# An adaLN transformer block on one core: the causal mask moves from TensorE into VectorE's row maximum, and the layer normalisations are cut into six pieces and placed anew

**Profile.** How to read it: one execution, slowest core, us unless ns; L and a number is a source line. 1 busy time by engine, 2 the same in 40 slices (tenths; PEclk the granted TensorE clock), 3 DMA queues, 4 the chain that set the end, 5 groups by cost and what they waited for, 6 DMA issues and landing times.

```text
span 800.4 us, 15890 instructions
## 1 busy us (share of the span) xinstructions
PE 737.8 (92%) x4808; PEld 454.9 (57%) x4808; DVE 623.4 (78%) x1180; ACT 592.9 (74%) x1352; POOL 575.5 (72%) x456
## 2 busy tenths in 40 slices
PE   6879989999979999999999898999999899989865
PEld 4345555666536666666646565666646566656422
DVE  3689999999788989897718988897718989886345
ACT  3478888999747889798708888797708889785336
POOL 0698889889677778888727878888737879881204
PEclk8799999999999999999999999999999999999979
DMA  8343444243203222222203222222203222120000
GB/s 308 88 132 80 132 116 123 54 100 87 79 1 80 54 53 61 47 55 54 53 28 80 56 64 47 51 54 54 53 27 80 54 66 56 46 48 1 27 0 27
DMA packets 31877, 53.52 MB, mean 67 GB/s; under 512 B 5296, under 2 KB 8368, under 8 KB 31792
## 3 DMA queue, kind: packets, MB, share of 16 engines
q1 hardware_dynamic: 31792, 52.48, 25.3%
HBM read 16.81 MB, written 2.10 MB: 24 GB/s over the span
## 4 chain that ended last, share of the span: by engine, by line
PE 72%; DVE 13%; ACT 5%; issue 5%; POOL 2%; DMA 2%; DVEq 0%; POOLq 0%; ACTq 0%; SPq 0%
PE t_bank L1084 15%; PE q_bank L1084 13%; PE k_bank L1084 13%; PE ctx_bank L1084 11%; PE s_bank L1084 9%; PE t_bank L1145 6%; DVE pT_split L856 3%; ACT s_bank L647 2%; DMA x_in<-in_xT 2%; DVE h_split L828 1%; DVE prob L848 1%; DVE turned L836 1%; DVE arena L822 1%; PE s_bank L1132 1%; PE t_bank L1110 1%
## 5 line engine op out<-in xcount | busy, mean ns | idle before, releaser
L531 POOL TENSOR_TENSOR rotated<-rotated,turned 128x512 f32<-128x512 f32 x128 | 179.0, 1399 | 10.0
L528 POOL TENSOR_TENSOR rotated<-swapped,cos_sin 128x512 f32<-128x512 f32 x128 | 165.3, 1291 | 8.3 <-DMA swapped<-biased 7.9
L627 ACT ACTIVATE pT_split<-t_bank 128x512 f16<-128x512 f32 (+1 forms) x192 | 94.6, 523 | 58.1 <-PE t_bank L1145 57.9
L647 ACT ACTIVATE s_bank<-s_bank,neg_max 128x512 f32<-128x512 f32 (+3 forms) x256 | 129.0, 507 | 3.7 <-DVE neg_max L863 3.7
L1084 PE MATMUL s_bank<-k_split,q_split 128*128 128x512 f16 (+3 forms) x768 | 126.9, 301 | 0.0
L856 DVE SCALAR_TENSOR_TENSOR pT_split<-t_bank,pT_split 128x512 f16<-128x512 f32 (+1 forms) x192 | 109.0, 594 | 22.3 <-ACT pT_split L627 21.1
L548 POOL TENSOR_TENSOR k_split<-rotated,k_split 128x512 f16<-128x512 f32 x64 | 75.0, 1172 | 67.9 <-ACT k_split L641 67.9
L1084 PE MATMUL ctx_bank<-pT_split,v_split 128*128 128x512 f16 (+3 forms) x768 | 114.8, 299 | 0.0
L1145 PE MATMUL t_bank<-ident,prob 128*128 128x128 f32 x640 | 94.3, 275 | 21.8 <-DVE pT_split L856 10.3
L863 DVE TENSOR_REDUCE neg_max<-s_bank 128x1 f32<-128x512 f32 (+3 forms) x256 | 112.2, 480 | 0.0
L1084 PE MATMUL q_bank<-h_split,w_split 128*128 (+1 forms) x384 | 96.3, 388 | 9.5 <-issue 7.4
(11 more groups left out here) (139 smaller groups left out, 1249.9 us busy)
## 6 DMA issues: line engine op xcount, KB each, us to landing
swapped<-biased SPq DMA_DIRECT2D x256, 128.0 KB, 2.3
residual<-in_wqkvT SPq DMA_DIRECT2D x9, 512.0 KB, 6.8
x_in<-in_xT SPq DMA_DIRECT2D x4, 512.0 KB, 4.5
scratch<-in_woT SPq DMA_DIRECT2D x4, 512.0 KB, 3.7
residual<-in_xT SPq DMA_DIRECT2D x4, 512.0 KB, 4.9
out_T<-residual SPq DMA_DIRECT2D x8, 256.0 KB, 2.0
arena<-in_wqkvT SPq DMA_DIRECT2D x3, 512.0 KB, 7.9
prob<-in_wmod SPq DMA_DIRECT2D x1, 1024.0 KB, 10.7
```

The costliest lines, as they stand in the source:

```text
L528: nc.gpsimd.tensor_tensor(rotated[:, i], swapped[:, i], cos_sin[:, 1], ALU.mult).then_inc(rope_sin, 1)
L531: nc.gpsimd.tensor_tensor(rotated[:, i], rotated[:, i], turned[:, i], ALU.add).then_inc(rope_done, 1)
L627: nc.scalar.activation(pT_split[:, (j + 1) % 2, 0, t_cols(use)], bank[:, 0:t_width(use)], ACT.Copy, scale=P_SCALE).then_inc(pT_hi, 1)
L647: nc.scalar.activation(s_flat[:, o:o + w], s_flat[:, o:o + w], ACT.Exp, bias=neg_max[:, j % 2, qt:qt + 1], accum_out=row_sum[:, j % 2, qt: ...
```

**Old kernel.**

| | kernel before |
|---|---|
| median of 3 runs | 804.9 us |
| profiled execution | 802.16 us, span 800.4 us, mean granted TensorE clock 0.978 |
| busy: TensorE, VectorE, ScalarE, GpSimd | 737.8, 623.4, 592.9, 575.5 us |
| mask products (L1132, TensorE) | x256, 220 ns each from start to end |
| row maxima (L863, VectorE) | x256, 112.2 us |
| epsilon adds of the normalisations (L817) and of the mean squares (L957, VectorE) | 8 x 691 ns and 8 x 424 ns |
| one normalisation on VectorE | two differences 688 + 680, one epsilon add 691, two scalings 1291 each, two low parts of about 899 each: 6.4 us |
| chain that ended last | TensorE 72%, VectorE 13%, ScalarE 5%, issue 5% |

**Computes.**

```python
h = _layernorm(x) * (1 + ca) + sa
q, k, v = (heads(h @ W.T + b) for W, b in ((Wq, bq), (Wk, bk), (Wv, bv)))
q, k = apply_rope(q), apply_rope(k)
scores = einsum('bhqd,bhkd->bhqk', q, k) / sqrt(128)
scores = where(tril(ones((512, 512), bool)), scores, finfo(float32).min)
context = einsum('bhqk,bhkd->bhqd', softmax(scores), v)
x = x + ga * (merge(context) @ Wo.T + bo)
h = _layernorm(x) * (1 + cb) + sb
f = square(relu(h @ ternary(W_fc).T))
return x + gb * (_rms_norm(f) @ ternary(W_proj).T)
```

**Patch.** Five things change together. (1) TensorE no longer adds the mask. VectorE's row maximum becomes one operation that computes -(scores + mask) over the whole tile, writes it back into PSUM, and takes its minimum; the mask is now 128x512 (zeros, and the triangle in the last 128 columns). The exponential then has scale -1. (2) The epsilon is no longer added by VectorE: ScalarE's logarithm reads PSUM directly and has the epsilon as its bias, for both the layer normalisations and the mean squares. (3) A layer normalisation is cut into six pieces instead of four (each of the last four takes one of the two blocks of 128 features), and the pieces stand at other heads: the second sequence's first normalisation at heads 1 to 6, the third's at 7 and 11 to 15, the fourth's whole in the output product of the second sequence (before, it was in heads 9 to 12). (4) The loop over the two middle sequences is written out. (5) Small buffers of the ternary weights share memory with another tile, and the fourth sequence's input and the first ternary weights are loaded later.

```diff
+NO_MIN = 3e38
...
-        mask = sb("mask", [P, P], BF16)
+        mask = sb("mask", [P, S], BF16)
...
-        ones_f = sb("ones_f", [P, P], F32)
+        ln_eps = sb("ln_eps", [P, 1], F32)
+        rms_eps = sb("rms_eps", [P, 1], F32)
...
+        NORM_ORDER = [(SA, 0), (SA, 1), (SA, 2), (SB, 0), (SA, 3), (SB, 1), (SB, 2), (SB, 3)]
 
         def first_norm(b):
-            norm = Norm(b, b, x_in, h_split[:, :, :, b * S:(b + 1) * S], SA, CA)
-            if b >= 2:
-                norm.d, norm.sq = (slots_a[:, 2:4], slots_a[:, 4:6])[::5 - 2 * b]
-                norm.sum, norm.rs = slots_b[:, 2], slots_b[:, 3]
+            norm = Norm(b, x_in[:, :, :], h_split[:, :, :, b * S:(b + 1) * S], SA, CA)
+            if b == 2:
+                norm.d, norm.sq = x_in[:, :, :], slots_a[:, 4:6]
+                norm.sum, norm.rs = slots_b[:, 4], slots_b[:, 5]
+            if b == 3:
+                norm.d, norm.sq = x_in[:, :, :], h2_split[:, :, :, :].rearrange("p t c n -> p (t c n)").bitcast(F32)\
+                    .rearrange("p (c n) -> p c n", c=DC)
+                norm.sum, norm.rs = ffn_sq, spare
             return norm
 
         def second_norm(b):
-            return Norm(b + B, b, x_mid, h2_split, SB, CB)
-
-        def pieces(norm, early=None):
-
-            return [(early, 3) if early else None] + [(norm, k) if norm else None for k in range(3)]
-
-        def schedule(eng, quad, out_product, norm_step, ffn, unrolled=False):
-
-
-            for q in range(3):
...
-            batch(0, LOOP_BASE, LOOP_BASE % 2, 0, BIAS_USES, first_norm(3))
-            bank = SECOND_BASE % 2
-            if unrolled:
-                for b in range(1, B - 1):
-                    batch(b, (b - 1) * BATCH_USES + SECOND_BASE, bank, 1, 0)
-            else:
-                with eng.Fori(1, B - 1) as b:
-                    batch(b, b * BATCH_USES + (SECOND_BASE - BATCH_USES), bank, 1, 0)
...
+            return Norm(b, x_mid, h2_split, SB, CB)
...
+        FIRST_STEPS = {1: [(1, 0)], 2: [(1, 1)], 3: [(1, 2)], 4: [(1, 3)], 5: [(1, 4)], 6: [(1, 5)], 7: [(2, 0)], 11: [(2, 1)], 12: [(2, 2)], 13: [(2, 3)], 14: [(2, 4)], 15: [(2, 5)]}
+        SECOND_STEPS = {0: [0], 1: [1], 2: [2], 3: [3, 4], 4: [5]}
+
+        def norm_pieces(g, j):
+
+            pieces = [(first_norm(b), piece) for b, piece in FIRST_STEPS.get(g * J + j, [])]
+            if g > QUADS:
+                b = (g - 1) // QUADS - 1
+                pieces += [(second_norm(b), piece) for piece in SECOND_STEPS.get((g - 1) % QUADS * J + j, [])]
+            return pieces
+
+        def schedule(eng, quad, out_product, norm_step, ffn, uses):
+
+
+            for g in range(B * QUADS + 1):
+                lead = g % QUADS
+                b, lag = g // QUADS, (lead - 1) % QUADS
+                after = b - 1 if lead == 1 and b > 0 else None
+                part = (g - 6) % QUADS
+                spread = (part, (g - 6) // QUADS) if g >= 6 and part < 3 else None
+                quad(g, b, lead * J, lag * J, uses, first=g == 0, drain=g == B * QUADS, after=after, ffn=spread)
+                if lead == 0 and g > 0:
+                    out_product(b - 1, uses)
+            for step in range(6):
+                norm_step(step, second_norm(B - 1), uses)
+            ffn(B - 1, uses)
...
-            for tile, value in ((ident, 0.0), (ident_b, 0.0), (mask, 0.0), (ones_d, 1.0 / D), (ones_f, 1.0 / F)):
+            for tile, value in ((ident, 0.0), (ident_b, 0.0), (mask, 0.0), (ones_d, 1.0 / D),
+                                (ln_eps, LN_EPS), (rms_eps, RMS_EPS)):
...
-            nc.gpsimd.affine_select(out=mask[:, :], in_=mask[:, :], compare_op=ALU.is_ge, fill=MASKED, base=0,
+            nc.gpsimd.affine_select(out=mask[:, S - P:S], in_=mask[:, S - P:S], compare_op=ALU.is_ge, fill=MASKED, base=0,
...
-            def inverse_root(x, log_done, done, count):
-
-                nc.scalar.activation(x, x, ACT.Ln).then_inc(log_done, 1)
-                act.wait_ge(log_done, count + 1)
+            def inverse_root(x, eps, sources, done, uses, scale=1.0):
+
+                half = S // sources
+                for part in range(sources):
+                    u, bank = uses.next()
+                    act.wait_ge(t_full, u + 1)
+                    act.wait_ge(t_free, u)
+                    nc.scalar.activation(x[:, part * half:(part + 1) * half], bank[:, 0:half], ACT.Ln,
+                                         bias=eps[:, 0:1], scale=scale).then_inc(t_free, 1)
+                act.wait_ge(t_free, u + 1)
                 nc.scalar.activation(x, x, ACT.Exp, scale=-0.5).then_inc(done, 1)
 
             def norm_step(step, norm, uses):
-                apply_norm(step, norm, uses.next() if step < 2 else None)
-
-            def apply_norm(step, norm, use):
-                if step < 2:
-                    act.wait_ge(t_free, use[0] + 1)
+
                 if step == 0:
-                    for c in range(DC):
-                        nc.scalar.activation(norm.sq[:, c], norm.d[:, c], ACT.Square).then_inc(ln_squared, 1)
+                    square_differences(norm, *uses.next())
                 if step == 1:
-                    inverse_root(norm.rs, ln_log, ln_rstd, norm.L)
-                if step == 2:
-                    for c in range(DC):
-                        act.wait_ge(ln_norm, norm.L * DC + (c + 1))
-                        nc.scalar.activation(norm.to[:, 0, c], norm.d[:, c], ACT.Identity,
-                                             bias=mod[:, norm.shift, c, column(norm.b)]).then_inc(ln_hi, 1)
+                    inverse_root(norm.rs, ln_eps, 1, ln_rstd, uses)
+                if step in (2, 3):
+                    c = step - 2
+                    act.wait_ge(ln_norm, norm.L * DC + (c + 1))
+                    nc.scalar.activation(norm.to[:, 0, c], norm.d[:, c], ACT.Identity,
+                                         bias=mod[:, norm.shift, c, column(norm.b)]).then_inc(ln_hi, 1)
+
+            def square_differences(norm, u, _):
+
+                act.wait_ge(t_free, u + 1)
+                for c in range(DC):
+                    nc.scalar.activation(norm.sq[:, c], norm.d[:, c], ACT.Square).then_inc(ln_squared, 1)
...
                     nc.scalar.activation(s_flat[:, o:o + w], s_flat[:, o:o + w], ACT.Exp,
-                                         bias=neg_max[:, j % 2, qt:qt + 1],
+                                         bias=neg_max[:, j % 2, qt:qt + 1], scale=-1.0,
                                          accum_out=row_sum[:, j % 2, qt:qt + 1]).then_inc(exp_done, 1)
...
-                for _ in range(MS_USES):
-                    u, _ = uses.next()
-                act.wait_ge(t_free, u + 1)
-                inverse_root(ffn_rr, f_log, f_rrms, b)
+                inverse_root(ffn_rr, rms_eps, MS_USES, f_rrms, uses, scale=D / F)
...
                     nc.vector.tensor_tensor(norm.d[:, 1], x[:, 1], bank[:, :], ALU.subtract).then_inc(t_free, 1)
                 if step == 1:
-                    u, bank = uses.next()
-                    dve.wait_ge(t_full, u + 1)
-                    nc.vector.tensor_scalar(norm.rs, bank[:, :], LN_EPS, None, ALU.add).then_inc(t_free, 1)
-                if step == 2:
+                    uses.next()
+                if step in (2, 3):
+                    c = step - 2
                     dve.wait_ge(ln_rstd, L + 1)
                     dve.wait_ge(mod_ready, 2 if norm.shift == SA else 6)
-                    for c in range(DC):
-                        nc.vector.scalar_tensor_tensor(out=norm.d[:, c], in0=norm.d[:, c],
-                                                       scalar=mod[:, norm.scale, c, column(norm.b)], in1=norm.rs,
-                                                       op0=ALU.mult, op1=ALU.mult).then_inc(ln_norm, 1)
-                if step == 3:
-                    for c in range(DC):
-                        dve.wait_ge(ln_hi, L * DC + (c + 1))
-                        nc.vector.scalar_tensor_tensor(out=norm.to[:, 1, c], in0=norm.d[:, c],
-                                                       scalar=mod[:, norm.shift, c, column(norm.b)], in1=norm.to[:, 0, c],
-                                                       op0=ALU.add, op1=ALU.subtract).then_inc(ln_lo, 1)
+                    nc.vector.scalar_tensor_tensor(out=norm.d[:, c], in0=norm.d[:, c],
+                                                   scalar=mod[:, norm.scale, c, column(norm.b)], in1=norm.rs,
+                                                   op0=ALU.mult, op1=ALU.mult).then_inc(ln_norm, 1)
+                if step in (4, 5):
+                    c = step - 4
+                    dve.wait_ge(ln_hi, L * DC + (c + 1))
+                    nc.vector.scalar_tensor_tensor(out=norm.to[:, 1, c], in0=norm.d[:, c],
+                                                   scalar=mod[:, norm.shift, c, column(norm.b)], in1=norm.to[:, 0, c],
+                                                   op0=ALU.add, op1=ALU.subtract).then_inc(ln_lo, 1)
 
...
```

(74 more changed lines are left out.)

134 lines of the change are left out of this document (51 added, 83 removed).

**After the run.** The kernel now needs 2.9% less time.

| | before | after |
|---|---|---|
| median | 804.96 us (804.52 to 805.59, 4 runs) | 781.89 us (780.96 to 783.59, 4 runs) |
| ratio | | 0.971, 95% interval 0.9683 to 0.9737 |
| profiled execution: span | 800.4 us | 779.2 us |
| TensorE busy, and span less busy | 737.8, 62.6 us | 723.9, 55.3 us |
| VectorE busy | 623.4 us | 615.0 us |

The change makes the kernel 23.1 us faster; 12.4 were forecast. Of the 21.2 us of the two spans, TensorE's shorter work has 13.9 and its shorter idle time 7.3.

A forecast was written before the change was run, and what follows sets the result against it. TensorE alone was taken to pace plain heads (9.34 us each), with VectorE nearly full as well from 100 to 180 us. Terms -8.6, -2.5, +2, -2, -1.3 and zero for unrolling total -12.4: 792.5 us, range 783 to 802.

The forecast's parts named there:

- The mask products leave TensorE: Plain heads behind about 140 us: 0.23 us less in each of 50 heads, three quarters kept, -8.6 us.
- The price of the mask on VectorE: Each head: handing out the reduced value costs VectorE half of ScalarE's 214 ns, estimated at 0.45 us a head.
- The early stretch: Before about 140 us: fourth normalisation (6.4 us) and two epsilon adds of 0.69 leave VectorE, 14 x 0.45 come: -2.5 us.
- The moved normalisation's products in an output product: Fourth normalisation's two products with ones land in an output product where TensorE is full: +2 us.
- Shorter waits on normalisation pieces: TensorE's waits on normalisation pieces shrink: -2 us.
- Writing out the loop: Unrolling the loop over the two middle sequences: counted as zero.
- The tail: Kernel's end: one add of 0.69 and two of 0.42 leave the chain, partly given back by a second logarithm: -1.3 us.
- The epsilons: Adds leaving: two of 0.69 us from VectorE early; one of 0.69 and two of 0.42 from the tail's chain.
- The rival: Masked maximum takes half as long again, 0.96 us more a head: +3 and +5.5, about 813 us; slower given 0.09.

**Why the forecast had the right direction and half of the size.**

The main cause of the gain is the new places of the normalisation pieces, which take VectorE work out of the early heads, where weights are split. With only the places (and the loads that go with them) put back the changed kernel took 793.0 us instead of 781.9, 11.1 of the 23.1 us; about 3 of the 11.1 are one head in which TensorE's clock then fell. The early heads show it by themselves: the seven behind the first took 72.2 us before, 65.1 after, 72.7 with the places put back, and 64.8 with only the mask put back.

- **The mask products leave TensorE, where it sets the pace: -8.6 was forecast.** Right in mechanism, near in size. A plain head went from 9.34 to 9.12 us as computed. Against the changed kernel with the mask alone put back, 28 heads gained about 0.2 us, 6.3 us together; that kernel took 788.4 us, 6.5 more. The heads with the longest feed-forward products kept their 11.07 us.
- **The price of the mask on VectorE, 0.45 us a head: the first step that failed.** It was half of what ScalarE pays to read out a sum (214 ns), four times. Measured start to start it is 0.12 us for a head's four tiles: the read of the reduced value takes 0.14 us, but the next operation starts with it. Over the 14 early heads that alone is 14 x 0.33 = 4.6 us of VectorE work charged that never came.
- **The early stretch, -2.5: the step that failed most.** Measured: the ninth head's context leaves PSUM 10.6 us earlier (137.8 us, not 148.4), which is 8.1 of the 10.7 us that the forecast was short. The sum had the fourth sequence's normalisation (6.4 us of VectorE) and 1.4 us of epsilon adds leave and 6.3 us of mask come. Besides the false price of the mask it left two things out. First, the third sequence's normalisation moves as well: in the seven heads behind the first VectorE's work fell by 7.2 us (68.0 to 60.8) and the time by 7.1, while the eight heads behind them took up the third's last operations and were still 0.6 us shorter. Second, the pieces get cheaper by standing one to a head: the same four operations took 5.3 us in two pairs (741 and 1758 ns, 1178 and 1757 ns) and take 3.1 us singly (874, 745, 745, 743 ns). Another 3.0 us were gained ahead of the first eviction, 2.2 of which the old places take back. The sum also set its 14 heads before about 140 us, where only eight contexts had left.
- **Why the second of a pair took 1758 ns.** It waited for GpSimd. In the traces before and after, all 23 scalings and low parts (VectorE operations on 512 columns in SBUF) that took over 0.8 us started while a GpSimd operation was running and ended 0.55 us behind its end; with none running, or at most 0.2 us of it left, they took 0.74 to 0.75 us. By the Trainium skill (SBUF — State Buffer, "Terms") VectorE and GpSimd share a port pair, held for a whole instruction, so that the loser waits. The traces agree, with the 23 cases above.
- **Which engine paces the early heads.** The forecast called VectorE nearly full (38 of 40 us), and that holds, with slack: 4.8 us of added VectorE work lengthened nine heads by 2.4 us and filled VectorE to 99%; 6.4 us of added GpSimd work lengthened them by 1.6 us. When the pieces moved, the time fell one for one with VectorE's work, but work of every engine left with them (against the kernel with the old places VectorE 6.8, GpSimd 4.6, ScalarE 4.3, TensorE 2.6 us for 7.6 us of time), so each engine's share stays open.
- **The moved normalisation's products in an output product, +2.** Right: that output product went from 31.4 to 33.1 us, and back to 31.4 with the old places.
- **Shorter waits on normalisation pieces, -2.** Too small. The twelve heads behind the three output products take 5.4 us less in all (115.3 to 109.9), the mask's share included; with only the places put back 4.2 us return, 3.0 of them in one head in which TensorE waited 2.0 us and its clock then fell. A wait of 1.7 us there could also cost clock: with mask and loop changed but the old places, TensorE waited 1.69 us for VectorE, the granted clock then went from 2.4 to 1.2 GHz, and a head took 12.0 us instead of 10.5. This kernel took 799.7 us, 2.4 less than with the loop alone written out, although 32 of its heads were 0.2 us shorter. With mask, loop and new places the longest waits behind the three output products are 0.4, 1.0 and 1.3 us, and in the profiled execution the clock stays at 2.4 GHz in those heads. So the mask's gain and the places' gain may not simply add: the mask is worth 6.5 us with the new places, and 2.4 us with the old ones, a difference of medians whose runs overlap (791.3 to 800.9 and 798.4 to 805.6 us).
- **Writing out the loop, 0: wrong.** The loop's one turn left TensorE idle for 2.23 us with no releaser, and the head across it took 11.83 us; with only the loop written out it took 9.34, and the kernel 802.2 us against 804.1. The gap was in the trace before, as an "issue" wait of TensorE.
- **The tail, -1.3.** From the last context eviction to the end 44.6 us became 44.1: the adds did leave, but less than half of the forecast came. The mean granted clock of the tail was lower after (0.83, not 0.86), which hides part of it; no run separates the two.
- **The epsilons and the six pieces.** The forecast had them in several terms, and no run tried either alone. Two kernels with the mask moved, the loop written out and the old places differ mainly in them: 799.7 us without, 793.0 with, 6.7 by the medians, with ranges that overlap.
- **The rival, 813 us for a masked maximum half as dear again,** did not occur: the maxima cost 6% more (1.92 + 0.12 us).

**What to carry to other kernels.**

Price a stretch by the engine that is full in that stretch, and look for what can leave it for a stretch where that engine has room: moving normalisation pieces out of the full heads, one to a head or into an output product where VectorE was busy for 17.9 of 40.5 us, was worth more (11.1 us) than removing TensorE instructions from 64 heads (6.5 us). Count every piece that changes its place, not only the one that leaves the stretch for good. A wait of TensorE of 1.7 us can cost about as much again in clock, so spread what causes it over more heads before shaving the busy engine. Before pricing a VectorE operation on SBUF from a mean, look at what GpSimd does as it starts. Read the waits marked "issue" at a loop's turn before calling a written-out loop free of effect.

**What the runs showed of the hardware.**

- VectorE's masked maximum is two instructions in the trace, and at 255 of 256 places the second (0.14 us) starts together with the operation behind it: three tiles take 1.37 us start to start, 0.11 more than the plain maximum.
- A 128x512 VectorE operation of a normalisation with its operands in SBUF took 0.74 to 0.75 us, or 0.87 to 1.77 us if a GpSimd operation was running as it started: it then ended 0.55 us behind that operation's end, in 23 of 23 cases. If VectorE's started first, GpSimd's starting within it didn't lengthen it (747 ns at 450.34 us of the kernel before, GpSimd's starting 0.24 us behind it).
- A TensorE wait of 1.69 us was followed by a stretch at 1.2 GHz in one kernel. A wait of 1.8 us at head 34 was followed by one in the kernel with only its loop written out and not in the kernel before. That this makes the times of one kernel spread (791.3 to 800.9 us in one case) is likely but not shown: the 791.3 us execution has no trace.
